# Silu of z in a stretch of its own at step 17, and gcn, mamba and gate outputs laid out as 128 rows and column halves of 64

## The chip, the cores and the metric

One NeuronCore of one Trainium2 chip runs the whole program in one launch. The metric is device time in microseconds. An execution is profiled apart from the timed ones; its busy times, waits and order of work are what the views show. PE is the matmul engine (PEld its weight loads), DVE, ACT and POOL the three elementwise engines, SP the engine that issues most transfers.

## What is computed

32 sequences of 256 tokens with 192 features pass an embedding with a trace memory, a fixed attention, a feed-forward part, the block this change is about, and a mixture of 8 experts. The block, cut to what matters (`xn` is the layer norm of `x`):

```python
x_gcn = xn @ gcn_w + gcn_b + conv(xn, conv_w, 7 taps) + conv_b
xm, z = split(xn @ m_in_w)
xm = silu(causal_conv4(xm) + m_conv_b)
dt, B, C = split(xm @ m_xproj_w); dt = softplus(dt @ m_dt_w + m_dt_b)
h_t = exp(dt * A) * h_(t-1) + dt * B * xm      # 384 channels x 16 states
y = (sum_n(h * C) + m_D * xm) * silu(z)
x_mamba = y @ m_out_w
gate = sigmoid(x_gcn @ gate_gcn_w + x_mamba @ gate_mamba_w + biases)
fused = gate * x_gcn + (1 - gate) * x_mamba
out = layernorm(fused @ out_w + out_b + x)
```

## The kernel before

The engines' programs are written out by hand; every order in them is the order of the code, and semaphores (`Event`) tie them. There are stages: A (embedding), setup (`setup_pe`, products such as L1035), B (attention and feed-forward), C (the block above), D (routing and experts). Only stage C and its loads change.

Stage C walks over 16 blocks of 512 tokens (two sequences). A block has 24 steps, one for each of 6 tiles (64 channels of 384) times 4 groups of states. Step k of a block `i`: ACT writes the decays (`decay`, L1484 and L1499) to PSUM, POOL makes the driving term (`dbx_step`, L803), DVE scans (`scan_dve`, L1957) and multiplies with C (`product_dve`, L1965), PE adds up the states with four products of 32 output rows side by side (`state_sum`, L1294). ACT's decay k+2 waits for DVE's product k, so ACT has two steps of lead.

All the rest of a block is laid between these steps, at fixed places in `body_pe`, `body_act`, `body_dve` and `body_gp`: the front of block i+1 (transposes, `conv_in`, `x_proj` L1211 at step 12, `dt_proj` L1218 at step 14, `z_proj` L1202 and L1204 at steps 20, 21 and 0) and the back of block i-1: `mamba_out` (L1257) at steps 3 and 5, `gate_pe` (L1270) at 7 and 9, tanh at 11, the fuse on POOL at 14, `out_pe` (L1280) at 17, then on DVE at step 18 `out_dve` (L1908 and on), between scan 18 and product 18. Block i's own `gcn` (L1234, 22 products) is spread over steps 16 to 23 by the table `GCN_AT`. ACT at step 11:

```python
                if k == 11:
                    if front:
                        xm_silu_act(act, i + 1, 1 - j)
                    z_silu_act(act, i)
                    if back:
                        tanh_act(act, i - 1)
                    exp_ln_table(act)
                    if front:
                        low_act(act, i + 1)
```

`low_act` (L1580) copies the rows of `x_proj`, which waits for the silu of x (L1569). Silu and tanh need one table of ACT, exp and ln another.

The 192 features of x_gcn, x_mamba and the gate lie as two halves of 96 rows by 512 tokens: `xg`, `xmb` and `gate` are [96, 2, 512], each half from one product group of 96 output rows into bank 7. `xmb` has a 97th row of ones in its second half, against which `wout` has the output bias.

Of the kernel before, what the change touches and what calls it, by code (L numbers as in the profile page):

```python
# [19 lines left out]
ACT = mybir.ActivationFunctionType  # L20
# [5 lines left out]
P = 128  # L26
# [25 lines left out]
LOW = D - P  # L52
# [50 lines left out]
def build(nc, d, out):  # L103
    ctx = ExitStack()
    with ctx:  # L105
# [60 lines left out]
        wgg = sb("wgg", [KP, KT, D])  # L166
        wgm = sb("wgm", [KP, KT, D])
        wout = sb("wout", [KP + 1, KT, D])
# [3 lines left out]
        gcb, cvb = vc[0:KP, 4:6], vc[0:KP, 6:8]  # L172
        ggb, gmb = vc[0:KP, 8:10], vc[0:KP, 10:12]
        cw = vc[:, 12:24].rearrange("p (a b) -> p a b", b=CTAPS)
        cb, dskip = vc[:, 24:27], vc[:, 30:33]
        xgb, gateb = vc[0:KP, 34:36], vc[0:KP, 36:38]
# [143 lines left out]
        xg = carve(KP, KT, BT)  # L320
        xmb = carve(KP + 1, KT, BT)
# [9 lines left out]
        gate = xnC.rearrange("p t f -> p (t f)")[0:KP, :].rearrange("p (k t) -> p k t", k=KT)  # L331
# [60 lines left out]
        mo_kept = event("mamba_out_kept", KT)  # L392
        gt_ready = event("gate_ready", KT)
# [199 lines left out]
        def _(sp):  # L593
# [40 lines left out]
            sp.dma_start(vc[0:KP, 4:12], d["vc_fm"]).then_inc(s_wc, 16)  # L634
# [14 lines left out]
            sp.wait_ge(s_wc, 16 * 44)  # L649
# [163 lines left out]
        def diff_gp(gp, i):  # L813
# [4 lines left out]
            nc.gpsimd.tensor_tensor(xg, xg, xmb[0:KP], ALU.subtract).then_inc(diff.sem, 1)  # L818

        def fuse_gp(gp, i):  # L820
# [4 lines left out]
            nc.gpsimd.tensor_tensor(xmb[0:KP], gate, xmb[0:KP], ALU.add).then_inc(fuse.sem, 1)  # L825
# [395 lines left out]
        def gcn(pe, i, j, a, b, front=True):  # L1221

            for n in range(a, b):
# [6 lines left out]
                elif r == 0:  # L1230
# [3 lines left out]
                last = nc.tensor.matmul(ps[0:KP, 7, :], wconv[0:rows, r, m * KP:(m + 1) * KP],  # L1234
                                        xnT[j][0:rows, k, :, tap:tap + SEQ], start=(r == 0), stop=(r == CPROD - 1))
# [11 lines left out]
        def mamba_out(pe, i, j, m, more=True):  # L1247
# [8 lines left out]
            for k in range(DT3):  # L1256
                last = nc.tensor.matmul(ps[0:KP, 7, :], wmo[:, k, m * KP:(m + 1) * KP], xm[j][:, k, :],  # L1257
                                        start=(k == 0), stop=(k == DT3 - 1))
# [1073 lines left out]
```

## Time and profile before

| | before |
|---|---|
| runs | 3239.39, 3243.87, 3247.99 us, median 3243.87 |
| profiled execution | 3240.44 us, of which the span of the trace 3238.4 |
| granted clock, mean over the span | 0.88 |
| busy over the span | PE 2764.7, DVE 1875.0, POOL 1765.3, ACT 1561.1 us |
| stage C, from about 700 to 2345 us | half of the span |

The granted clock is a share of PE's 2.4 GHz. A busy time over the whole span mixes stages with different limits, so it says little here; the views are read by stage. Times in rows are in us from the start of the span, a duration stands behind the start.

### The profile page before, as it was taken

To read this page: it belongs to the slowest core of one execution; us is meant where nothing else is said; L and a number is where in the kernel's file an instruction comes from. 1 tells how busy PE (TensorE), PEld (TensorE's weight loads), DVE (VectorE), ACT (ScalarE), POOL (GpSimd) and SP (SyncE) were. 2 spreads that over 40 slices of the span, in tenths; PEclk is the share of its full clock that TensorE was granted. 3 is DMA by queue.
4 is the path that set the end of the run, shared out by engine and by line. 5 is a ranking of instruction groups with operands and counts; after the bars stand their busy time and mean duration, and the time that the engine had idled before them with its cause. 6 is when DMAs were issued, how large, how long until landed. Compare 5 with 4: busy or idle time off the path is not lost. (4 is left out here: it accounts for less than half of the span.)

```text
span 3238.4 us, 48883 instructions
## 1 busy us (share of the span) xinstructions
PE 2764.7 (85%) x13980; PEld 1704.5 (53%) x13981; DVE 1875.0 (58%) x3023; ACT 1561.1 (48%) x3501; POOL 1765.3 (55%) x1031
## 2 busy tenths in 40 slices
PE   4779999966889889889889888986666599999998
PEld 4557777742233323333323333332255599999998
DVE  2322233315999999999999999999577411111111
ACT  1202322224776776776776776776333223323332
POOL 5401111105777888887878887888367533333333
PEclk8759999987889899889889889888855699999999
DMA  4310000003333223333223333322042577777775
GB/s 120 96 36 13 15 15 15 10 15 107 116 101 113 95 91 111 111 111 111 95 88 105 111 111 111 104 96 89 16 144 97 140 164 160 162 164 162 161 164 114
DMA packets 169127, 320.36 MB, mean 99 GB/s; under 512 B 27716, under 2 KB 108189, under 8 KB 168774
## 3 DMA queue, kind: packets, MB, share of 16 engines
q1 hardware_dynamic: 140230, 286.95, 29.7%
q0 software_dynamic: 28800, 32.40, 5.9%
q14 instruction: 70, 0.57, 0.1%
q8 instruction: 27, 0.44, 0.1%
HBM read 247.28 MB, written 59.49 MB: 95 GB/s over the span
## 5 line engine op out<-in xcount | busy, mean ns | idle before, releaser
L1957 DVE TENSOR_TENSOR_SCAN ps<-ps,arena 128x1024 f32<-128x1024 f32 x384 | 878.2, 2287 | 100.1 <-ACT ps L1499 82.2
L803 POOL TENSOR_TENSOR arena<-arena 128x1024 f32<-128x1024 f32 x336 | 786.0, 2358 | 63.0 <-DMA arena<-u_scratch 29.9
L1499 ACT ACTIVATE ps<-arena,nega 128x255 f32<-128x255 f32 x1536 | 634.4, 458 | 2.8 <-DMA arena<-dt_scratch 2.8
L1965 DVE TENSOR_TENSOR arena<-ps,arena 128x1024 f32<-128x1024 f32 x384 | 469.3, 1222 | 11.2
L739 POOL DMA_INDIRECT out_dram<-arena x136 | 212.0, 1559 | 465.3 <-DVE arena L2002 329.3
L976 PE MATMUL ps<-arena 96*128 96x128 f32 x3264 | 388.4, 276 | 0.0
L976 PEld LDWEIGHTS ps<-arena 96*128 96x128 f32 x3264 | 384.2, 193 | 0.0
L1294 PE MATMUL ps<-arena,fold 128*32 128x256 f32 x3072 | 269.1, 438 | 125.5 <-DVE arena L1965 123.5
L1234 PE MATMUL ps<-arena,wconv 128*96 128x512 f32 (+1 forms) x704 | 369.1, 657 | 1.9 <-ACT arena L1598 1.9
L2002 DVE TENSOR_SCALAR arena<-ps,arena 128x192 f32<-128x192 f32 x136 | 56.8, 418 | 513.7 <-PE ps L992 513.7
L1441 ACT ACTIVATE arena<-ps 128x768 f32<-128x768 f32 x136 | 110.2, 810 | 454.0 <-PE ps L976 454.0
L992 PE MATMUL ps<-arena 128*128 x1632 | 287.4, 326 | 0.0
L1294 PEld LDWEIGHTS ps<-arena,fold 128*32 128x32 f32 x3072 | 69.9, 116 | 411.4 <-DVE arena L1965 285.3
L1186 PE MATMUL ps<-arena,wcx 128*128 128x512 f32 x576 | 274.3, 613 | 6.2 <-ACT arena L1555 3.4
L992 PEld LDWEIGHTS ps<-arena 128*128 128x128 f32 x1632 | 261.8, 190 | 0.0
L760 POOL TENSOR_TENSOR arena<-arena,exps_half 128x4 f32<-128x4 f32 x32 | 32.4, 1012 | 384.6 <-DVE arena L1840 384.6
L1234 PEld LDWEIGHTS ps<-arena,wconv 128*96 128x96 f32 (+1 forms) x704 | 112.6, 177 | 214.6 <-issue 200.8
L1484 ACT ACTIVATE ps<-arena 128x4 f32<-128x4 f32 x384 | 64.6, 168 | 316.4 <-DVE arena L1965 315.6
L1186 PEld LDWEIGHTS ps<-arena,wcx 128*128 128x128 f32 x576 | 105.7, 192 | 146.1 <-issue 131.9
L1856 DVE TENSOR_TENSOR arena<-arena,ps 128x768 f32<-128x768 f32 x16 | 15.2, 953 | 277.5 <-PE ps L1106 277.5
L1128 PE MATMUL ps<-arena 96*128 96x512 f32 x384 | 170.0, 592 | 1.1 <-ACT arena L1459 1.1
L729 POOL DMA_INDIRECT slots_scratch<-arena x128 | 127.6, 997 | 41.5 <-issue 41.2
(262 smaller groups left out, 3956.6 us busy)
## 6 DMA issues: line engine op xcount, KB each, us to landing
arena<-w_dram SPq DMA_DIRECT2D x136, 576.0 KB, 4.9
arena<-dt_scratch SPq DMA_DIRECT2D x96, 512.0 KB, 3.9
arena<-u_scratch SPq DMA_DIRECT2D x96, 512.0 KB, 5.1
arena<-bc_scratch SPq DMA_DIRECT2D x120, 256.0 KB, 3.8
arena<-slots_scratch SPq DMA_DIRECT2D x136, 97.0 KB, 3.5
dt_scratch<-arena SPq DMA_DIRECT2D x96, 128.0 KB
u_scratch<-arena SPq DMA_DIRECT2D x96, 128.0 KB
out_dram<-H SPq DMA_DIRECT2D x16, 384.0 KB, 2.6
```

Source lines behind the costliest of these rows:

```text
L729: gp.indirect_dma_start(out=slots, out_offset=bass.IndirectOffsetOnAxis(ap=slots_i[j][:, k, t:t + 1], axis=0), in_=send[j][:, t, k, :], in ...
L739: gp.indirect_dma_start(out=out, out_offset=bass.IndirectOffsetOnAxis(ap=tok_s[j], axis=0), in_=ys[j], in_offset=None, compute_op=ALU.add) ...
L803: nc.gpsimd.tensor_tensor(quarters(hb[k % HRING]), quarters(ub[q % 2]), state_row(Bb[j][m], k), ALU.mult)\
L976: last = nc.tensor.matmul(ps[:, 2 * j + f // 3, (f % 3) * P:(f % 3 + 1) * P], w, xT[j][:, k, :], start=(k == 0), stop=(k == KT - 1))
L992: ins = nc.tensor.matmul(ps[:, 5 + h, 0:D], hTs[h][:, f, :], w, start=(f == 0), stop=(f == FT - 1))
L1128: last = nc.tensor.matmul(ps[:, 6 + f % 2, :], w0[:, k, f * P:(f + 1) * P], x2T[:, k, :], start=(k == 0), stop=(k == KT - 1))
L1186: last = nc.tensor.matmul(ps[:, 5 + f, :], wcx[:, r, f * P:(f + 1) * P], xnT[j][0:P, k, :, tap:tap + SEQ], start=(r == 0), stop=(r == CTAP ...
L1234: last = nc.tensor.matmul(ps[0:KP, 7, :], wconv[0:rows, r, m * KP:(m + 1) * KP], xnT[j][0:rows, k, :, tap:tap + SEQ], start=(r == 0), stop ...
L1294: last = nc.tensor.matmul(ps[32 * s:32 * s + 32, 4, t0:t0 + SEQ], fold[:, :], quarter(hb[k % HRING], s), start=(m == 0), stop=(m == GROUPS ...
L1499: last = nc.scalar.activation(quarter(buf, s)[:, 1:SEQ], quarter(dtb[q % 2], s)[:, 1:SEQ], ACT.Exp, scale=nega[:, c:c + 1])
L1957: V.tensor_tensor_scan(out=da, data0=da, data1=buf, initial=0.0, op0=ALU.mult, op1=ALU.add).then_inc(scan.sem, 1)
L1965: V.tensor_tensor(quarters(hb[k % HRING]), quarters(decay_buf(k)), state_row(Cb[j][k % GROUPS], k), ALU.mult).then_inc(hc.sem, 1)
```

## The change

Silu of z leaves step 11 and gets its own place at step 17, after decay 19, with its own two table loads (silu's and back to exp's). The layout of 192 features becomes 128 rows by 512 tokens, and the other 64 rows of the two sequences above each other as 128 rows by 256 tokens: `xg`, `xmb` and `gate` are [128, 768]. So the second half of a product group is two products of 64 output rows and 256 columns, in the upper and lower half of bank 7. The gate's products have the 64-row part as operand and so come on 128 or on 64 rows; the first half waits once in its middle for its own first sum. The output product takes a bias product of one row, one on 128 and one on 64 rows for each of four token tiles.

```diff
-        xg = carve(KP, KT, BT)
-        xmb = carve(KP + 1, KT, BT)
+        xg = carve(P, BT + SEQ)
+        xmb = carve(P, BT + SEQ)
...
-            for dst, name in ((wconv, "wconv"), (wxp, "wxp"), (wmo, "wmo"), (wgg, "wgg"), (wgm, "wgm")):
+            for dst, name in ((wconv, "wconv"), (wxp, "wxp"), (wmo, "wmo")):
                 sp.dma_start(dst[:, :, :], d[name]).then_inc(s_wc, 16)
-            sp.dma_start(wout[0:KP, :, :], d["wout"]).then_inc(s_wc, 16)
-            sp.dma_start(wout[KP:KP + 1, 1, :], d["outb"].rearrange("(o f) -> o f", o=1)).then_inc(s_wc, 16)
+            for dst, name in ((wgg, "wgg"), (wgm, "wgm"), (wout, "wout")):
+                sp.dma_start(dst[0:KP, 0, :], d[name][:, 0, :]).then_inc(s_wc, 16)
+                sp.dma_start(dst[KP:P, 0, :], d[name][0:P - KP, 1, :]).then_inc(s_wc, 16)
+                for h in range(2):
+                    sp.dma_start(dst[LOW * h:LOW * (h + 1), 1, :], d[name][P - KP:KP, 1, :]).then_inc(s_wc, 16)
...
+            sp.dma_start(b1row[:, :], d["outb"].rearrange("(o f) -> o f", o=1)).then_inc(s_wc2, 16)
...
-                last = nc.tensor.matmul(ps[0:KP, 7, :], wconv[0:rows, r, m * KP:(m + 1) * KP],
-                                        xnT[j][0:rows, k, :, tap:tap + SEQ], start=(r == 0), stop=(r == CPROD - 1))
+                flags = dict(start=(r == 0), stop=(r == CPROD - 1))
+                if m == 0:
+                    last = nc.tensor.matmul(ps[:, 7, :], wconv[0:rows, r, 0:P], xnT[j][0:rows, k, :, tap:tap + SEQ],
+                                            **flags)
+                else:
+                    for h in range(SPB):
+                        last = nc.tensor.matmul(ps[LOW * h:LOW * (h + 1), 7, 0:SEQ], wconv[0:rows, r, P:D],
+                                                xnT[j][0:rows, k, h, tap:tap + SEQ], **flags)
...
-            ops = [(w, x[0:KP], k) for w, x in ((wgg, xg), (wgm, xmb)) for k in range(KT)]
-            for n, (w, x, k) in enumerate(ops):
-                last = nc.tensor.matmul(ps[0:KP, 7, :], w[:, k, m * KP:(m + 1) * KP], x[:, k, :],
-                                        start=(n == 0), stop=(n == 3))
+            half = lambda h: slice(LOW * h, LOW * (h + 1))
+            cols = lambda h: slice(h * SEQ, (h + 1) * SEQ)
+            ops = ((wgg, xg), (wgm, xmb))
+            if m == 0:
+
+                for h, (w, x) in enumerate(ops):
+                    if h == 1:
+                        last.then_inc(gt_rows.sem, 1)
+                        pe.wait_ge(gt_rows.sem, gt_rows.at(i))
+                    nc.tensor.matmul(ps[:, 7, :], w[:, 0, 0:P], x[:, part(0)], start=(h == 0), stop=False)
+                    for n, (w, x) in enumerate(ops):
+                        last = nc.tensor.matmul(ps[:, 7, cols(h)], w[half(h), 1, 0:P], x[half(h), part(1)],
+                                                start=False, stop=(h == 1 and n == 1))
+            else:
+                for n, (w, x) in enumerate(ops):
+                    for h in range(SPB):
+                        nc.tensor.matmul(ps[half(h), 7, 0:SEQ], w[:, 0, P:D], x[:, cols(h)], start=(n == 0), stop=False)
+                    for h in range(SPB):
+                        last = nc.tensor.matmul(ps[half(h), 7, 0:SEQ], w[half(h), 1, P:D], x[half(h), part(1)],
+                                                start=False, stop=(n == 1))
...
             for t in range(TPB):
-                for k in range(KT):
-                    last = nc.tensor.matmul(tile_in(5, t), xmb[0:KP + k, k, t * P:(t + 1) * P], wout[0:KP + k, k, :],
-                                            start=(k == 0), stop=(k == KT - 1))
+                h, at = t // 2, BT + t % 2 * P
+                rows = slice(LOW * h, LOW * (h + 1))
+                nc.tensor.matmul(tile_in(5, t), ones[:, :], b1row[:, :], start=True, stop=False)
+                nc.tensor.matmul(tile_in(5, t), xmb[:, t * P:(t + 1) * P], wout[:, 0, :], start=False, stop=False)
+                last = nc.tensor.matmul(tile_in(5, t), xmb[rows, at:at + P], wout[rows, 1, :], start=False, stop=True)
             last.then_inc(out_ready.sem, 1)
...
                 if k == 11:
                     if front:
                         xm_silu_act(act, i + 1, 1 - j)
-                    z_silu_act(act, i)
                     if back:
                         tanh_act(act, i - 1)
                     exp_ln_table(act)
                     if front:
                         low_act(act, i + 1)
+                if k == 17:
+                    z_silu_act(act, i)
+                    exp_ln_table(act)
...
-            V.memset(xmb[KP:KP + 1, 1, :], 1.0)
```

`mamba_out` changes as `gcn` does; the loads of the vector constants are split in the same way, the elementwise operations on `xg`, `xmb` and `gate` take the new shapes (128x768 for 96x1024; the copies out of bank 7 take 128x512 and 128x256 for twice 96x512), and the waits count 55 and 5 loads for 44 and 4.

On PE, step 17 of a middle block, with the state sums of steps 16 and 17 around it (fold), gcn (wconv) and the out product (wout). Before:

```order
L1234 MATMUL ps<-arena,wconv 96x512 x4
L766 REGISTER_ALU
L1294 MATMUL ps<-arena,fold 32x256 x4
L1277 ISA
L1280 MATMUL ps<-wout,arena 128x192 x8
L1234 MATMUL ps<-arena,wconv 96x512 x2
```

Now:

```order
L1245 MATMUL ps<-arena,wconv 128x512 x4
L775 REGISTER_ALU
L1332 MATMUL ps<-arena,fold 32x256 x4
L1313 ISA
L1317 MATMUL ps<-b1row,ones 128x192
L1318 MATMUL ps<-wout,arena 128x192
L1319 MATMUL ps<-wout,arena 128x192
...
L1245 MATMUL ps<-arena,wconv 128x512 x2
```

The eight products are twelve, the three kinds in turn, four times; the place is the same.

On ACT, steps 17 and 18 of a middle block: the decays (L1484, L1499) for step 19 and step 20. Before:

```order
L1484 ACTIVATE ps<-arena 128x4
L1499 ACTIVATE ps<-arena,nega 128x255 x4
L766 REGISTER_ALU
L1484 ACTIVATE ps<-arena 128x4
L1499 ACTIVATE ps<-arena,nega 128x255 x4
L1628 ACTIVATE arena<-arena 128x4
```

Now:

```order
L1522 ACTIVATE ps<-arena 128x4
L1537 ACTIVATE ps<-arena,nega 128x255 x4
L1612 ACT_TABLE_LOAD
L1612 ACTIVATE arena<-arena 128x1536
L1542 ACT_TABLE_LOAD
L775 REGISTER_ALU
L1522 ACTIVATE ps<-arena 128x4
L1537 ACTIVATE ps<-arena,nega 128x255 x4
L1669 ACTIVATE arena<-arena 128x4
```

Two loads and silu of z stand between the two decays.

## Rows read from the trace of the kernel before

**Rows 1.** Windows, all engines: busy us (instructions) per engine, PEclk, DMA share, GB/s

```profile
780.00:2280.00 1500.00, 1304.14 (x5341) 454.45 (x5334) 1395.60 (x1109) 1065.73 (x2622) 1219.53 (x583) 0.89 0.31 104
```

**Rows 2.** Waits of DVE in blocks 1 to 14: total us, times, longest

```profile
DVE ps L1957 <- ACT ps L1499: 73.6, 39, 4.0
```

**Rows 3.** Timeline of DVE: start, us, line, op, [idle before <-releaser]

```profile
1399.44 2.30 DVE L1957 TENSOR_TENSOR_SCAN ps<-ps,arena 128x1024 f32<-128x1024 f32 x1 [3.99 <-ACT ps L1499]
...
1411.55 2.29 DVE L1957 TENSOR_TENSOR_SCAN ps<-ps,arena 128x1024 f32<-128x1024 f32 x1
...
1417.21 1.36 DVE L1908 SCALAR_TENSOR_TENSOR arena<-H,arena,ps 128x192 f32<-128x192 f32 x4
...
1452.19 2.30 DVE L1957 TENSOR_TENSOR_SCAN ps<-ps,arena 128x1024 f32<-128x1024 f32 x1 [0.90 <-ACT ps L1499]
...
1477.92 2.30 DVE L1957 TENSOR_TENSOR_SCAN ps<-ps,arena 128x1024 f32<-128x1024 f32 x1 [0.67 <-ACT ps L1499]
```

**Rows 4.** Timeline of ACT, the same two blocks

```profile
1421.05 0.18 ACT L1484 ACTIVATE ps<-arena 128x4 f32<-128x4 f32 x1 [4.15 <-DVE arena L1965]
...
1489.78 1.48 ACT L1574 ACTIVATE arena<-arena 128x1536 f32<-128x1536 f32 x1
...
1492.22 1.28 ACT L1504 ACT_TABLE_LOAD   x1
1493.51 0.59 ACT L1580 ACTIVATE PT<-ps 44x512 f32<-44x512 f32 x1
```

**Rows 5.** Timeline of PE, the same two blocks

```profile
1413.25 2.88 PE L1280 MATMUL ps<-wout,arena 96*128 96x192 f32 x16
1415.97 1.88 PE L1234 MATMUL ps<-arena,wconv 128*96 128x512 f32 x4
...
1425.36 1.13 PE L1202 MATMUL ps<-arena,wz_wdt 128*128 128x512 f32 x2
1426.42 1.12 PE L1204 MATMUL ps<-arena,wz_wdt 64*128 64x512 f32 x2
...
1433.83 3.68 PE L1234 MATMUL ps<-arena,wconv 128*96 128x512 f32 x8
1437.44 0.64 PE L1294 MATMUL ps<-arena,fold 128*32 128x256 f32 x8
...
1471.77 1.96 PE L1270 MATMUL ps<-arena,wgg 96*96 96x512 f32 x4
...
1475.28 2.74 PE L1186 MATMUL ps<-arena,wcx 128*128 128x512 f32 x6
...
1489.95 2.77 PE L1211 MATMUL ps<-arena,wxp 128*44 128x512 f32 x6 [0.22 <-ACT arena L1569]
```

**Rows 6.** Timeline of PE, block 0, the x_proj products

```profile
816.15 4.47 PE L1211 MATMUL ps<-arena,wxp 128*44 128x512 f32 x6 [1.82 <-ACT arena L1569]
```

**Rows 7.** Windows of L1035 (setup), then of L1218 (step 14): PE, PEld, PEclk

```profile
176.00:180.00 4.00, 4.00 (x14) 3.46 (x13) 0.50 0.28 4
...
1494.20:1495.50 1.30, 1.30 (x3) 0.62 (x4) 1.00 0.00 0
1495.50:1497.50 2.00, 2.00 (x4) 0.47 (x2) 0.63 0.00 0
```

**Rows 8.** Timelines: scan 17 (DVE) and the out product (PE), blocks 3 and 8

```profile
1122.56 2.28 DVE L1957 TENSOR_TENSOR_SCAN ps<-ps,arena 128x1024 f32<-128x1024 f32 x1
...
1123.69 2.88 PE L1280 MATMUL ps<-wout,arena 96*128 96x192 f32 x16
...
1603.99 2.29 DVE L1957 TENSOR_TENSOR_SCAN ps<-ps,arena 128x1024 f32<-128x1024 f32 x1
...
1606.75 2.88 PE L1280 MATMUL ps<-wout,arena 96*128 96x192 f32 x16
```

**Rows 9.** Waits of the SP queue around the setup: total us, times, longest

```profile
SPq L529 <- POOL arena L886: 25.8, 1, 25.8
```

**Rows 10.** Timeline of PE, the tail of stage C, the out product

```profile
2328.56 4.68 PE L1280 MATMUL ps<-wout,arena 96*128 96x192 f32 x16 [6.90 <-DVE arena L1927]
```

More of the change, by code:

```diff
@@ L633, in _ @@
             sp.dma_start(fold[:, :], d["pick"][0:32, :].unsqueeze(1).broadcast_to([32, 4, 32])).then_inc(s_wc, 16)
-            sp.dma_start(vc[0:KP, 4:12], d["vc_fm"]).then_inc(s_wc, 16)
+            for rows, c, src in ((slice(0, KP), 4, d["vc_fm"][:, 0::2]), (slice(KP, P), 4, d["vc_fm"][0:P - KP, 1::2]),
+                                 (slice(0, LOW), 5, d["vc_fm"][P - KP:KP, 1::2]),
+                                 (slice(LOW, P), 5, d["vc_fm"][P - KP:KP, 1::2])):
+                sp.dma_start(vc[rows, c:12:2], src, allow_slow_non_contiguous=True).then_inc(s_wc, 16)
             sp.dma_start(vc[:, 12:33], d["vc_ch"]).then_inc(s_wc, 16)
@@ L824, in fuse_gp @@
             gp.wait_ge(fuse.sem, fuse.at(i, 1))
[L825 removed]
+            nc.gpsimd.tensor_tensor(xmb, gate, xmb, ALU.add).then_inc(fuse.sem, 1)
         def u_gp(gp, i, j, f):
@@ L1256, in mamba_out @@
             for k in range(DT3):
-                last = nc.tensor.matmul(ps[0:KP, 7, :], wmo[:, k, m * KP:(m + 1) * KP], xm[j][:, k, :],
-                                        start=(k == 0), stop=(k == DT3 - 1))
+                flags = dict(start=(k == 0), stop=(k == DT3 - 1))
+                if m == 0:
+                    last = nc.tensor.matmul(ps[:, 7, :], wmo[:, k, 0:P], xm[j][:, k, :], **flags)
+                else:
+                    for h in range(SPB):
+                        last = nc.tensor.matmul(ps[LOW * h:LOW * (h + 1), 7, 0:SEQ], wmo[:, k, P:D],
+                                                xm[j][:, k, h * SEQ:(h + 1) * SEQ], **flags)
             last.then_inc(mo_ready.sem, 1)
@@ L1597, in gcn_act @@
                 act.wait_ge(fuse.sem, fuse.at(i - 1))
-            nc.scalar.activation(xg[:, m, :], ps[0:KP, 7, :], ACT.Identity, bias=xgb[:, m:m + 1])\
+            nc.scalar.activation(xg[:, part(m)], ps[:, 7, part(0) if m == 0 else slice(0, SEQ)], ACT.Identity,
+                                 bias=xgb[:, m:m + 1])\
                 .then_inc(gcn_kept.sem, 1)
@@ L1604, in mo_act @@
                 act.wait_ge(out_ready.sem, out_ready.at(i - 1))
-            nc.scalar.activation(xmb[0:KP, m, :], ps[0:KP, 7, :], ACT.Copy).then_inc(mo_kept.sem, 1)
+            nc.scalar.activation(xmb[:, part(m)], ps[:, 7, part(0) if m == 0 else slice(0, SEQ)], ACT.Copy)\
+                .then_inc(mo_kept.sem, 1)
         def gate_act(act, i, m, front=True):
@@ L1612, in gate_act @@
                     act.wait_ge(xnT_ready.sem, xnT_ready.at(i + 2))
-            nc.scalar.activation(gate[:, m, :], ps[0:KP, 7, :], ACT.Identity, scale=0.5, bias=gateb[:, m:m + 1])\
+            nc.scalar.activation(gate[:, part(m)], ps[:, 7, part(0) if m == 0 else slice(0, SEQ)], ACT.Identity,
+                                 scale=0.5, bias=gateb[:, m:m + 1])\
                 .then_inc(gt_kept.sem, 1)
@@ L1621, in half_act @@
             act.wait_ge(gt_tanh.sem, gt_tanh.at(i))
-            nc.scalar.activation(gate, gate, ACT.Identity, scale=0.5, bias=half[0:KP, :]).then_inc(gt_half.sem, 1)
+            nc.scalar.activation(gate, gate, ACT.Identity, scale=0.5, bias=half).then_inc(gt_half.sem, 1)
         def rs_x_act(act, i, j):
@@ L1926, in fuse_dve @@
             dve.wait_ge(fuse.sem, fuse.at(i, 1))
-            V.tensor_tensor(xmb[0:KP], gate, xmb[0:KP], ALU.add).then_inc(fuse.sem, 1)
+            V.tensor_tensor(xmb, gate, xmb, ALU.add).then_inc(fuse.sem, 1)
         def tail_dve(dve, i):
```

31 lines of the change are left out of this document (18 added, 13 removed).

## The prediction

> **What bounds the kernel now.** I read the windows by stage first. Stages A and B and the expert stage have the same operations before and after; the change lies in stage C, from about 700 to 2345 us. [rows 1] show that stage's body: DVE is busy 1395.60 of 1500 us, PE 1304.14, the others less. So DVE's own work is the floor, and whatever makes DVE wait is paid in full. The waits of DVE [rows 2] give the rest: 73.6 us in 39 waits for ACT's decays, and next to nothing for the others. The timeline of DVE over one block [rows 3] places them. I call the scans (L1957) by their step: scan 14 of block 6, at 1399.44, waits 3.99 us, and so does that of every block from 1 to 14; scans 3 and 10 of block 7, at 1452.19 and 1477.92, wait 0.90 and 0.67. Of the 73.6 us, 14 times 3.99 is 55.9; the other 17.7 are about 1.3 a block: 0.8 at step 3 and 0.45 at step 10 on average.
>
> Step 14 waits because ACT runs silu of x, silu of z, tanh, two table loads and the copy of the x_proj rows between two decays [rows 4]. Step 10 waits because ACT stands before the gate product of PE, which ends at 1475.28 [rows 5]. PE is behind there: nothing in rows 5 or beside them shows it idle before that product.
>
> **Silu of z.** Taking it out of step 11 shortens ACT's stretch by about 1.4 us (the row at 1489.78). But the copy at 1493.51 needs x_proj, whose three products start at 1489.95 and take 2.77 us [rows 4, 5]: it can start at 1492.76 at best, 0.75 sooner. That holds if x_proj runs at full clock. Today PE comes to it out of continuous work (idle 0.22). In block 0, which lacks the previous block's products, PE stood idle 1.82 us first, x_proj took 4.47, and the copy waited for it [rows 6]. With the cheaper products below PE will stand about 1.7 us before x_proj. So step 14 lies between -0.75 and +0.95 (that is 4.47 less 2.77, less 0.75); I take +0.1, since the idle time is nearest to block 0's.
>
> At step 17 the change adds two loads of 1.28 (the row at 1492.22) and the silu of 1.48 (the row at 1489.78): 4.04 us behind decay 19. ACT stands idle there today, 4.15 us before decay 20 [rows 4], so it costs nothing; POOL's product with silu of z comes two steps later. Block 0 has no out product in step 18, so DVE gets there sooner: about +0.7 once. The loads in the rows follow the activation before them with no gap. The Trainium skill, "ScalarE: Activation LUTs", section "What ACT_TABLE_LOAD costs", counts 1.28 us of load and 1.38 of drain for each switch; by it the stretch would be 6.8 us and decay 20 would come 0.8 us too late where DVE isn't held up otherwise. The trace shows no such drain.
>
> **Products in column halves.** A product of 512 columns costs 0.90 us: eight records (two a product) start at 1433.83 and the next work at 1437.44 [rows 5]. Two 64-wide products of 256 columns stand side by side; that this works is seen in the state sums, four abreast in 0.64. I take 0.45 to 0.57 a pair, 0.5. Then the second half of gcn (11 products), mamba_out (3) and gate (4) fall to about half: gcn saves 4.4 us of PE in steps 20 to 23, where nothing waits for PE, and mamba_out 1.2 before the gate product.
>
> **Changes of row height.** z_proj has one product on 128 rows, the next on 64. Their starts, 1425.36 and 1426.42 [rows 5], are 1.06 apart where 0.90 is the price without a change of height. So a change costs 0.15. The first gate half now has four such changes and a wait for its own sum in the middle: 3.51 becomes 3.6 + 0.6 + 0.2 = 4.4. It starts 1.4 sooner, so ends about 0.5 sooner: step 10 gains some 0.35 on average. The second gate half drops from 3.6 to 2.3.
>
> **The out product is the large term.** Today it is 8 products of 192 columns in 2.72 us (1413.25 to 1415.97), 0.34 each [rows 5]. Now it is 12: for each token tile one on 1 row (the bias), one on 128, one on 64. All twelve change the height: 12 x (0.34 + 0.15) = 5.9 us. No row shows a change between 1 and 128 rows; its bounds are 0 (12 x 0.34 = 4.1) and, from z_proj, 0.15. The Trainium skill, "TensorEngine Tiling (Array Packing)", section "Key Properties", says of every change of tiling mode that it drains the engine, heights of 32 rows too; that speaks for the upper bound, and lowers the chance of the rival "tiles are free" below.
>
> Then the clock. In the setup, products on 64 rows (L1035) kept PE busy for all of 176 to 180 us, and the granted clock stayed at 0.50, the lower of its two levels (1.2 of 2.4 GHz) [rows 7]. In step 14 the products have 13 rows (L1218); there it fell, to a mean of 0.63 over 1495.5 to 1497.5, after PE had been at them for 1.3 us at full clock and with PE still busy [rows 7]. Two thirds of the out product are of that kind, with gaps between. I expect the clock to fall inside it, and the last 4 of 12 to run at half: 8 x 0.49 + 4 x 0.98 = 7.8 us. Bounds: 5.9 (never falls) and 11.8 (low throughout). The Trainium skill, "TensorE: Matmul & The Clock Gate", Part 1, says that activity releases the throttle and idle gaps bring it back; by that rule an engine kept at work would hold 2.4 GHz here and the term would be 5.9. This is the first rival.
>
> DVE needs the out product 5.66 us after scan 17 starts (1417.21 against 1411.55, [rows 3]). The out product starts between 1.13 and 2.76 after that scan (least and most of the 15 blocks that have one, [rows 8]), 2.2 on average. So DVE waits 2.2 + 7.8 + 0.15 (the tail of the last record) - 5.7 = 4.4 us in step 18, against 0.05 now. Behind it stand product 18, decay 20 and everything after. Of this, step 3 gives back about 0.7 of its 0.8, since it waits for POOL's tail, which hangs on transfers started before step 18.
>
> **Small terms.** 8 added SP transfers for the three weights and 3 for the vectors: SP stands 25.8 us idle behind them [rows 9], nothing. The added load of the out bias at the head of stage C is one small transfer behind four, and a memset of DVE goes there: nothing. POOL's and ACT's gate operations shrink by a quarter, hidden except in the tail. The last block: step 18 like the others, +4.4, step 14 -1.6 (no x_proj there), -0.1 for the rest: +2.7. The tail after it is serial: the out product takes 4.68 us at mostly low clock [rows 10] and becomes about 11, the halves of mamba_out and gate and the shorter ACT and DVE operations give back 3.4: +3.
>
> **The sum.** Per block 4.4 - 0.7 - 0.35 + 0.1 = 3.45, 14 blocks: +48. Block 0 +0.7, last +2.7, tail +3: +54. The profiled execution took 3240.4 us, so 3294.8; the median of the runs, 3243.9, is 3.4 higher. I say 3295.
>
> **The rivals.** First, the clock holds through the out product: DVE waits 2.2 + 5.9 + 0.15 - 5.7 = 2.55; per block 1.6, 14 blocks +22, the rest +1: 3264. For: PE is not idle. Against: [rows 7]. Second, on the other side, tiles are free (a change of height costs nothing at small products): out takes 4.1, DVE waits 0.75 in step 18, step 3 gives 0.5 of it back, step 10 gives 0.35 and step 14 its full 0.75 if x_proj keeps the clock: -0.85 x 14 = -12, the rest -5: about 3223. It decides for faster where the out product stays under about 4.8 us. Against it stands z_proj's 1.06. With x_proj slow as in block 0 the same case gives 3235, no change. By the page's drain of the loads it would lose 0.8 a block more, which also ends at no change. Third, the clock stays low through all of out: 11.8 us, 7.5 a block, about 3350.
>
> **How the numbers follow.** Forecast 50%, its own range 3278 to 3325. The clock holds 22%. Tiles free 15%, two thirds of it faster. Low throughout 7%. Terms that cancel to no change 6%. About 0.3% (10 us) is what a measurement tells from no change. Slower by more: 50 + 22 + 7 less the edge of the second case = 77%; same 12%; faster 11%. Range: 3240 to 3332, which leaves out most of the free case, the low-throughout case and the tails.
>
> **What would show it.** Before the first operation of DVE's out step (now L1908) a wait of 3 to 5 us a block; the out product's records at 0.49 and 0.98 a product and a granted clock of 0.50 inside it; the wait before scan 14 between 3.2 and 5; scan 10's gone or small; scan 3's near 0.1; ACT's silu of z between decays 19 and 20 without anyone waiting. It is wrong if the out product takes under 5 us, or if step 18 has no wait.

## The result, and the profile after

The changed kernel takes 3287.93 us (median of 4 runs, 3287.39 to 3291.79), the kernel before beside it 3241.91 (3239.39 to 3247.99). The ratio is 1.0146, 95% interval 1.0132 to 1.0161: slower by 46 us, clear of the interval, as forecast (3295, range 3240 to 3332). Three single executions in the groups below took far longer (6819.8 and 6019.46 us of the kernel before, 3681.38 us of bank_gcn_later) and are in no ratio.

| | before | after |
|---|---|---|
| profiled execution, us | 3240.44 | 3288.34 |
| span of its trace, us | 3238.4 | 3286.4 |
| mean granted clock | 0.881 | 0.866 |
| a block, first scan to first scan, mean of blocks 2 to 13, us | 96.40 | 98.99 |

In the names of after, the scan is L2000 with its decay L1537, DVE's out step begins at L1951, and the out products are L1317 (bias, 1 row), L1318 (128 rows) and L1319 (64 rows). The waits of DVE from 860 to 2240 us (total us, times, longest):

```profile
DVE arena L1951 <- PE ps L1319: 59.2, 14, 4.6
DVE ps L2000 <- ACT ps L1537: 58.3, 42, 3.4
```

The first line was not there before. The second was 73.6 in [rows 2]. So DVE waits 59.2 us more for the out product and 15.3 less for decays. The timeline of DVE in blocks 6 and 7 of after shows where, to be read beside [rows 3]:

```profile
1410.96 2.30 DVE L2000 TENSOR_TENSOR_SCAN ps<-ps,arena 128x1024 f32<-128x1024 f32 x1 [3.37 <-ACT ps L1537]
...
1423.07 2.29 DVE L2000 TENSOR_TENSOR_SCAN ps<-ps,arena 128x1024 f32<-128x1024 f32 x1
...
1433.13 1.39 DVE L1951 SCALAR_TENSOR_TENSOR arena<-H,arena,ps 128x192 f32<-128x192 f32 x4 [4.31 <-PE ps L1319]
...
1467.41 2.30 DVE L2000 TENSOR_TENSOR_SCAN ps<-ps,arena 128x1024 f32<-128x1024 f32 x1 [0.33 <-ACT ps L1537]
...
1492.72 2.30 DVE L2000 TENSOR_TENSOR_SCAN ps<-ps,arena 128x1024 f32<-128x1024 f32 x1 [0.48 <-ACT ps L1537]
```

These are scan 14 (3.37, before 3.99), scan 17, the out step (4.31, before 0), scan 3 (0.33) and scan 10 (0.48). The out product that this step waited for, on PE:

```profile
1424.62 0.59 PE L1317 MATMUL ps<-b1row,ones 1*128 1x192 f32 x2
1425.13 0.59 PE L1318 MATMUL ps<-wout,arena 128*128 128x192 f32 x2
1425.66 0.59 PE L1319 MATMUL ps<-wout,arena 64*128 64x192 f32 x2
...
1428.25 0.65 PE L1318 MATMUL ps<-wout,arena 128*128 128x192 f32 x2
1428.83 1.01 PE L1319 MATMUL ps<-wout,arena 64*128 64x192 f32 x2
1429.77 1.00 PE L1317 MATMUL ps<-b1row,ones 1*128 1x192 f32 x2
1430.70 1.01 PE L1318 MATMUL ps<-wout,arena 128*128 128x192 f32 x2
1431.64 1.01 PE L1319 MATMUL ps<-wout,arena 64*128 64x192 f32 x2
1432.57 3.41 PE L1245 MATMUL ps<-arena,wconv 128*128 128x512 f32 x4
```

A row here is one product (two records). Read the distance between starts: 0.51 to 0.58 for the first eight, 4.21 us in all, then 0.93 for the last four, and 7.95 us from the first to the next work. The windows of the same stretch (length, then busy us and instructions of PE, PEld, DVE, ACT and POOL, then PEclk, DMA share, GB/s) show why the last four are slow:

```profile
1427.00:1428.00 1.00, 1.00 (x5) 0.56 (x4) 1.00 (x1) 1.00 (x4) 1.00 (x2) 1.00 0.59 225
1428.00:1429.00 1.00, 1.00 (x5) 0.49 (x5) 0.82 (x1) 0.98 (x3) 1.00 (x1) 0.83 0.52 194
1429.00:1430.00 1.00, 1.00 (x3) 0.56 (x4) 0.00 (x0) 0.99 (x2) 1.00 (x2) 0.50 0.27 96
```

PE is busy for all of each window, and the granted clock goes from 1.00 (2.4 GHz) to 0.50 (1.2 GHz).

ACT around silu of z at its new place (step 17), to be read beside [rows 4]:

```profile
1428.42 1.28 ACT L1612 ACT_TABLE_LOAD   x1
1429.72 1.48 ACT L1612 ACTIVATE arena<-arena 128x1536 f32<-128x1536 f32 x1
1431.22 1.28 ACT L1542 ACT_TABLE_LOAD   x1
1436.99 0.18 ACT L1522 ACTIVATE ps<-arena 128x4 f32<-128x4 f32 x1 [4.49 <-DVE arena L2008]
```

4.08 us from the first row to the end of the second load, no drain between them, and then ACT still stands idle 4.49 us before decay 20. (That idle time is long because DVE stands before the out product; silu_only below shows the same place without that wait.) The Trainium skill, "ScalarE: Activation LUTs", section "What ACT_TABLE_LOAD costs", counts a drain of 1.38 beside each load of 1.28; this trace agrees with the load and shows no drain. The first half of gate, and x_proj, on PE, beside [rows 5]:

```profile
1485.83 1.13 PE L1297 MATMUL ps<-arena,wgg 128*128 128x512 f32 x2
1486.88 0.70 PE L1299 MATMUL ps<-arena,wgg 64*128 64x256 f32 x2
1487.42 0.59 PE L1299 MATMUL ps<-arena,wgm 64*128 64x256 f32 x2
1488.07 1.12 PE L1297 MATMUL ps<-arena,wgm 128*128 128x512 f32 x2
...
1490.18 2.84 PE L1195 MATMUL ps<-arena,wcx 128*128 128x512 f32 x6
...
1405.67 2.77 PE L1220 MATMUL ps<-arena,wxp 128*44 128x512 f32 x6 [1.50 <-ACT arena L1607]
```

The half takes 4.35 us (1485.83 to 1490.18), and x_proj, in the block before, keeps full clock (2.77) though PE stood idle 1.50 before it.

### The profile page after: what moved, and what is told of

Its sections match the earlier page's. It is cut to its first block and busy times, and to the rows that moved or that the text cites. A ratio compares the mean times of both kernels' runs of the same rounds, so it can differ in the third digit from the quotient of the medians.

```text
span 3286.4 us, 50463 instructions
## 1 busy us (share of the span) xinstructions
PE 2756.3 (84%) x14748; PEld 1733.9 (53%) x14749; DVE 1875.7 (57%) x3022; ACT 1587.7 (48%) x3533; POOL 1741.2 (53%) x1031
## 5 line engine op out<-in xcount | busy, mean ns | idle before, releaser
L2000 DVE TENSOR_TENSOR_SCAN ps<-ps,arena 128x1024 f32<-128x1024 f32 x384 | 878.2, 2287 | 85.0 <-ACT ps L1537 66.1
L1537 ACT ACTIVATE ps<-arena,nega 128x255 f32<-128x255 f32 x1536 | 634.5, 459 | 3.0 <-DMA arena<-dt_scratch 3.0
L2008 DVE TENSOR_TENSOR arena<-ps,arena 128x1024 f32<-128x1024 f32 x384 | 469.3, 1222 | 11.2
L1245 PE MATMUL ps<-arena,wconv 128*128 128x512 f32 (+1 forms) x352 | 218.0, 759 | 0.0
L1899 DVE TENSOR_TENSOR arena<-arena,ps 128x768 f32<-128x768 f32 x16 | 15.3, 954 | 277.5 <-PE ps L1115 277.5
L2036 DVE COPY arena<-arena 128x1 f32<-128x1 f32 x136 | 20.4, 150 | 261.5 <-DMA out_dram<-arena 246.2
```

What stands on the lines that cost most here:

```text
L1245: last = nc.tensor.matmul(ps[:, 7, :], wconv[0:rows, r, 0:P], xnT[j][0:rows, k, :, tap:tap + SEQ], **flags)
L1537: last = nc.scalar.activation(quarter(buf, s)[:, 1:SEQ], quarter(dtb[q % 2], s)[:, 1:SEQ], ACT.Exp, scale=nega[:, c:c + 1])
L2000: V.tensor_tensor_scan(out=da, data0=da, data1=buf, initial=0.0, op0=ALU.mult, op1=ALU.add).then_inc(scan.sem, 1)
L2008: V.tensor_tensor(quarters(hb[k % HRING]), quarters(decay_buf(k)), state_row(Cb[j][k % GROUPS], k), ALU.mult).then_inc(hc.sem, 1)
```

## The experiments

Two tables first, since all runs are read by them. "vs before" is the ratio to the kernel before on the same chip, with its 95% interval. Most intervals are 2 to 3 thousandths wide, so two runs that differ by 2 to 4 us can't be told apart by them.

| run | us, median | vs before |
|---|---|---|
| silu_only | 3234.28 | 0.9973 (0.9963 to 0.9984) |
| layout_only | 3293.49 | 1.0157 (1.0143 to 1.0171) |
| out_by_height | 3231.98 | 0.9970 (0.9959 to 0.9982) |
| out_no_bias | 3234.33 | 0.9977 (0.9967 to 0.9986) |
| out_bank | 3233.73 | 0.9974 (0.9963 to 0.9984) |
| bias_four_times | 3340.58 | 1.0304 (1.0288 to 1.0320) |
| bias_128 | 3250.99 | 1.0025 (1.0015 to 1.0034) |
| gate_padded | 3231.42 | 0.9966 (0.9952 to 0.9979) |
| gcn_later | 3218.45 | 0.9923 (0.9909 to 0.9937) |
| gcn_17 | 3235.38 | 0.9974 (0.9963 to 0.9986) |
| silu_gcn_later | 3230.50 | 0.9962 (0.9949 to 0.9974) |
| bank_gcn_later | 3230.41 | 0.9964 (0.9951 to 0.9977) |

Idle time of DVE before its scans 3, 10 and 14 and in step 18, and the length of a block, as the mean of blocks 2 to 13 in the DVE timeline of each profile (us). "Sum" leaves scan 14 out. Each row is of one profiled execution; those of gcn_later (3212.25 us), gcn_17 (3229.20) and out_no_bias (3230.20) are the fastest of their runs, 4 to 6 us below their medians. Waits under 0.15 us are not counted.

| run | step 18 | scan 3 | scan 10 | sum | scan 14 | block |
|---|---|---|---|---|---|---|
| before | 0.06 | 0.83 | 0.48 | 1.37 | 3.99 | 96.40 |
| after | 4.25 | 0.32 | 0.46 | 5.03 | 3.36 | 98.99 |
| silu_only | 0 | 1.22 | 0.26 | 1.48 | 3.36 | 95.61 |
| layout_only | 4.30 | 0.32 | 0.44 | 5.06 | 3.79 | 99.53 |
| out_by_height | 0.39 | 0.54 | 0.58 | 1.51 | 3.36 | 95.55 |
| out_no_bias | 0.59 | 0.37 | 0.55 | 1.51 | 3.36 | 95.57 |
| out_bank | 0.44 | 0.79 | 0.52 | 1.75 | 3.35 | 95.82 |
| bias_four_times | 7.32 | 0.32 | 0.63 | 8.27 | 3.36 | 102.37 |
| bias_128 | 1.90 | 0.33 | 0.75 | 2.98 | 3.36 | 97.03 |
| gate_padded | 0.50 | 0.63 | 0.14 | 1.27 | 3.64 | 95.53 |
| gcn_later | 0.04 | 0.63 | 0.03 | 0.70 | 3.36 | 94.54 |
| gcn_17 | 1.48 | 0.33 | 0 | 1.81 | 3.36 | 95.74 |
| silu_gcn_later | 0 | 0.74 | 0.56 | 1.30 | 3.36 | 95.57 |
| bank_gcn_later | 0 | 1.04 | 0.62 | 1.66 | 3.36 | 95.53 |

### One part at a time

**silu_only**: the kernel before with

```diff
                 if k == 11:
...
-                    z_silu_act(act, i)
...
+                if k == 17:
+                    z_silu_act(act, i)
+                    exp_ln_table(act)
```

> The kernel before, with only silu of z and its table load moved from step 11 to step 17. Theory A (the loss of the change is DVE's wait for the out product in step 18, and the move of silu is a gain by itself): the wait of scan 14 falls from 3.99 to about 3.25 us a block, step 18 stays at 0, silu of z at step 17 holds nobody up; 14 x 0.75 = 10 us faster, about 3231 us, ratio 0.997. Rival B (the move of silu costs: two more table loads in step 17 push decay 20 late, or x_proj now starts after PE has stood idle and runs at half clock, 4.47 instead of 2.77 us): a wait of 1 us or more at step 20 or a wait of scan 14 of 4.5 to 5, so 3250 us or more.

Measured 3234.28. Theory A held at the place it names: scan 14 waits 3.36, step 18 nothing. Rival B is out: the clock held through x_proj in every block, in block 0 after 1.75 us of idle time. Of the 0.63 that scan 14 gives, 0.39 comes back at scan 3, and 0.22 leaves scan 10.

**layout_only**: the changed kernel with these lines moved back.

> The changed kernel with silu of z back at step 11. Theory A: step 18 waits 4.2 us a block as in the changed kernel, scan 14 waits about 3.9 again instead of 3.3; 14 x 0.65 = 9 us slower than the changed kernel, about 3297 us, ratio to the kernel before 1.017. Rival B (silu's move carries the loss): near the kernel before, 3245 us, with no wait in step 18.

Measured 3293.49: theory A, rival B out. The two parts nearly add up: the layout costs 51 us without silu's move (3293.5 against 3242.4) and 54 with it (3287.9 against 3234.3); silu's move gives 8 and 6.

### The out products

**out_by_height**: the out step of the changed kernel with its 12 products in another order.

```diff
             for t in range(TPB):
-                nc.tensor.matmul(tile_in(5, t), ones[:, :], b1row[:, :], start=True, stop=False)
-                nc.tensor.matmul(tile_in(5, t), xmb[:, t * P:(t + 1) * P], wout[:, 0, :], start=False, stop=False)
+                nc.tensor.matmul(tile_in(5, t), ones[:, :], b1row[:, :], start=True, stop=False,
...
+            for t in range(TPB):
+                nc.tensor.matmul(tile_in(5, t), xmb[:, t * P:(t + 1) * P], wout[:, 0, :], start=False, stop=False,
...
+            for t in range(TPB):
...
+                last = nc.tensor.matmul(tile_in(5, t), xmb[rows, at:at + P], wout[rows, 1, :], start=False, stop=True,
```

> The changed kernel with the same 12 products of the out step in another order: the four on 1 row, then the four on 128 rows, then the four on 64 rows, so 3 changes of row height where there were 12. Theory A (the height changes cost about 0.15 us each at full clock, and the time they add lets the clock fall inside the step): 12 x 0.34 + 3 x 0.17 = 4.6 us for the out products instead of 7.95, the wait of step 18 falls from 4.2 to 0.8 us, step 3 takes some 0.5 of that back; about 3245 us. Rival C (it is the number of products on few rows that brings the clock down, and changes of height cost nothing): the four on 1 row come first and the clock falls early, so the out products take 7 to 8 us as now, and the time stays near 3288.

Measured 3231.98. (This kernel's result lacks part of the output bias. Two token tiles share a PSUM bank, and here the second starts its sum before the first is done; that the start discards the bias of the first is the likely reason. Its instructions are all there, so its times can be read.) The timeline of PE:

```profile
1408.39 1.56 PE L1315 MATMUL ps<-b1row,ones 1*128 1x192 f32 x8
1409.88 1.57 PE L1318 MATMUL ps<-wout,arena 128*128 128x192 f32 x8
1411.38 0.93 PE L1323 MATMUL ps<-wout,arena 64*128 64x192 f32 x8
1412.24 1.99 PE L1245 MATMUL ps<-arena,wconv 128*128 128x512 f32 x4
```

3.85 us instead of 7.95 for the same 12 products, at a clock of 1.00. Four products and one change take 1.49 and 1.50: 4 x 0.34 + 0.13. So of the 5.2 us by which the step grew over the 2.72 of before, the order costs 4.1 and the four products more cost 1.1. Rival C is out. The expected 4.6 was too high because the four on 64 rows take 0.86 together, 0.22 each. The expected time (3245) was too high by more than that: its sum also left out what silu's move gives.

**out_no_bias**: the first product of each tile removed, so the output bias is left out.

> The changed kernel without the four products on 1 row that add the output bias: the bias is left out of the result. Eight products remain, each on another height than the one before. Theory A: 8 x 0.52 = 4.2 us if the clock holds, 5.0 if it falls for the last two; the wait of step 18 is 0.4 to 1.2 us, step 3 gets its wait back; 3242 to 3255 us. Rival C (height changes cost nothing): 8 x 0.34 = 2.7 us, no wait in step 18, about 3233 us.

Measured 3234.33, step 18 waits 0.59. The eight products start 0.52 apart, 1.04 a tile (4.17 us in all, at a clock of 1.00), as theory A has it; 0.34 each, rival C, is out. The time by itself would speak for C's 3233. It lies below A's 3242 because A's sum left silu's gain out (8 us by silu_only); the products decide, not the time.

**out_bank**: the order by height with the arithmetic whole.

```diff
+            for h in range(SPB):
+                pair = ps[:, 5 + h, 0:2 * D].rearrange("p (a d) -> p a d", a=2)
+                nc.tensor.matmul(pair, ones[:, :], b1row[:, :].unsqueeze(1).broadcast_to([1, 2, D]),
+                                 start=True, stop=False, skip_group_check=True)
...
+            for t in (0, 2, 1, 3):
```

> The changed kernel with the out products in order of height, and the bias as one product of 384 columns on 1 row for each pair of token tiles, since two tiles share a PSUM bank; then four on 128 rows, then four on 64 rows whose row halves alternate. The arithmetic is whole. Theory A: same columns and as many changes of height as in the order by height before, so the out products take 3.7 to 4.0 us, step 18 waits 0.3 us, the time is about 3231. Rival C (few rows bring the clock down early, the two wide products being more of it in a row): the clock falls inside the step, 6 us or more, a wait of 2 us, 3265.

Measured 3233.73, out products 3.83 us in its PE timeline (1409.74 to 1413.57). This is the change as proposed, with the loop of the out step reordered and its four bias products merged into two wide ones: 54 us below the changed kernel, and the same as silu_only, so the new layout in this order neither costs nor gives. Rival C is out.

### What brings the clock down

**bias_four_times**: out_bank with the loop over the two wide bias products run four times.

> The kernel of the run out_bank with each of its two bias products on 1 row issued four times over (the result is the same, since each starts the sum anew): 5.4 us of products on 1 row in a stretch without a change of height, then 2.4 us on 128 and 64 rows. Theory E (work on few rows brings the clock down by itself, with or without changes of height): the clock falls about 4 us into it, the out products take 10 us or more, step 18 waits 6 us or more, 3315 us or above. Rival F (the changes of height, and the gaps they leave, bring it down): 8 us in all, step 18 waits 4.2 us, about 3288, with the clock at 1.00 through the step.

Measured 3340.58, step 18 waits 7.32. The timeline of PE and the windows (PE, PEclk, DMA share, GB/s):

```profile
1443.03 6.44 PE L1317 MATMUL ps<-b1row,ones 1*128 1x384 f32 x16
1449.40 2.93 PE L1320 MATMUL ps<-wout,arena 128*128 128x192 f32 x8
1452.26 1.65 PE L1325 MATMUL ps<-wout,arena 64*128 64x192 f32 x8
1453.84 2.10 PE L1245 MATMUL ps<-arena,wconv 128*128 128x512 f32 x4
```

```profile
1446.00:1447.00 1.00, 1.00 (x4) 1.00 0.45 144
1447.00:1448.00 1.00, 1.00 (x4) 0.64 0.27 90
1448.00:1449.00 1.00, 1.00 (x3) 0.50 0.26 70
```

The clock falls inside the stretch of products on 1 row, at about 1447.3, 4.3 us after its start, with PE busy throughout and no change of height in it, and everything on 128 and 64 rows behind it runs at half. Rival F had 1.00 here and is out. Theory E, which had the fall about 4 us into the stretch and 6 us or more in step 18, holds.

**bias_128**: the changed kernel's own order, with the bias as a row of a block of 128 rows that is zero elsewhere.

```diff
-                nc.tensor.matmul(tile_in(5, t), ones[:, :], b1row[:, :], start=True, stop=False)
+                nc.tensor.matmul(tile_in(5, t), onesP[:, :], b1P[:, :], start=True, stop=False)
```

> The changed kernel in its own order of the out products, with the four bias products on 128 rows (a row of the bias and 127 rows of zeros) instead of 1 row: still 12 products, 8 changes of height instead of 12. Theory E (few rows bring the clock down): only the four products on 64 rows are left of that kind, the clock holds, 12 x 0.34 + 8 x 0.15 = 5.3 us, step 18 waits 1.4 us, about 3246. Rival F (changes of height bring it down): 8 changes, it falls for the last two or three products, 6.3 us, step 18 waits 2.3, about 3260. If neither changes anything (it is the count of 12 products), 3288.

Measured 3250.99, between E's 3246 and F's 3260, and step 18 waits 1.90, between their 1.4 and 2.3; what decides is the clock. Waits of DVE, and one window in the middle and one at the end of the out products (1414.38 to 1419.85, 5.47 us):

```profile
DVE arena L1956 <- PE ps L1324: 26.3, 14, 2.3
```

```profile
1416.00:1417.00 1.00, 1.00 (x6) 0.67 (x5) 1.00 (x2) 0.55 (x3) 1.00 (x1) 1.00 0.96 324
...
1419.00:1420.00 1.00, 1.00 (x6) 0.55 (x5) 0.00 (x0) 0.99 (x2) 1.00 (x2) 1.00 0.28 73
```

Eight changes of height, and the clock is 1.00 in every window of the six from 1414 to 1420. So it is not the changes that bring it down here: with the same order and the bias on 128 rows it holds, and with products on 1 row alone it fell. 5.47 less 12 x 0.34 leaves 1.39 for 8 changes, 0.17 each.

### Towards a version that beats both

**gate_padded**: out_bank, and in the first gate half the four products on 64 rows replaced by four on 128 whose other 64 weight rows are zero.

```diff
-                    if h == 1:
-                        last.then_inc(gt_rows.sem, 1)
-                        pe.wait_ge(gt_rows.sem, gt_rows.at(i))
...
+                    for h, wz in enumerate((w[:, 1, 0:P], wlow[:, n, :])):
+                        last = nc.tensor.matmul(ps[:, 7, cols(h)], wz, x[:, part(1)],
```

> The kernel of the run out_bank with the first half of the gate product on 128 rows throughout: its four products on 64 rows get weights whose other 64 rows are zero, and the wait in the middle goes. Theory A: the first gate half falls from 4.35 to 3.6 us, the wait of scan 10 from about 0.6 to 0 or 0.1, so 7 us faster than out_bank, about 3224. Rival D (what step 10 gives back is taken by step 3 or step 18, where DVE waits for something else anyway): no more than 2 us faster than out_bank.

Measured 3231.42, 2.3 below out_bank where theory A had 7: rival D. The half takes 3.55 us in the PE timeline (1374.17 to 1377.72), scan 10 loses 0.38 of its wait, and the block gets 0.29 shorter. In two of the twelve blocks scan 14 waited 5.07 and 5.04: PE had stood idle 2.23 and 2.02 us before x_proj, and its three products took 4.47 and 4.44 instead of 2.77. That is not what holds the block up: blocks 7 to 12, without it, take 95.3 to 95.6 each.

**gcn_later**: gate_padded, and

```diff
-GCN_AT = {16: 4, 17: 2,
+GCN_AT = {16: 2, 17: 4,
```

> The kernel of the run gate_padded with two of the four gcn products of step 16 issued behind the out products, in step 17. In that run the wait of scan 10 was gone, but the out products came later (2.0 to 2.5 us after scan 17) and step 18 waited 0.5 to 0.9 us. Theory A: they follow the gcn products of step 16, which take 1.3 us each at half clock, so they start 2.7 us sooner at most; their clock is then low for the first part, so they end about 1 us sooner, step 18 waits nothing; 15 x 0.7 = 10 us faster than gate_padded at best, and step 3 takes half of it: about 3225. Rival D (the total stays, since POOL's tail and the transfers behind it end step 3's wait whatever PE does): 3230 or more.

Measured 3218.45, ratio 0.9923: 25 us below the kernel before, 69 below the changed one, and the fastest of all. The out products start 0.13 to 0.71 us after scan 17 (blocks 1 to 14) where they started 1.2 to 2.5 after it, and in 12 of these 14 blocks step 18 waits for nothing:

```profile
1398.64 0.99 PE L1339 MATMUL ps<-arena,fold 128*32 128x256 f32 x8
1399.56 1.55 PE L1317 MATMUL ps<-b1row,ones 1*128 1x384 f32 x4
1401.04 1.57 PE L1320 MATMUL ps<-wout,arena 128*128 128x192 f32 x8
1402.54 0.92 PE L1325 MATMUL ps<-wout,arena 64*128 64x192 f32 x8
1403.39 3.71 PE L1249 MATMUL ps<-arena,wconv 128*128 128x512 f32 x8
```

```profile
1404.61 1.37 DVE L1958 SCALAR_TENSOR_TENSOR arena<-H,arena,ps 128x192 f32<-128x192 f32 x4
```

The gain is larger than either theory had it. In the other two blocks step 18 waits 0.29 and 0.24, and the clock tells why: it fell behind the products on 1 row, with PE busy, while the work was on 128 rows.

```profile
1209.72 1.55 PE L1317 MATMUL ps<-b1row,ones 1*128 1x384 f32 x4 [0.28 <-DVE arena L1942]
1211.21 2.51 PE L1320 MATMUL ps<-wout,arena 128*128 128x192 f32 x8
```

```profile
1211.00:1212.00 1.00, 1.00 (x5) 0.80 (x5) 0.96 (x2) 0.06 (x1) 1.00 (x2) 0.84 1.05 404
1212.00:1213.00 1.00, 1.00 (x5) 1.00 (x4) 1.00 (x1) 0.00 (x0) 1.00 (x1) 0.50 0.80 297
```

PE had stood idle 2.37 and 2.65 us between its work of the 10 us before. So sorting by height makes the fall rare, not impossible: in out_by_height, out_bank, gate_padded and bank_gcn_later the clock held in all 15 blocks that have this step, here in 12 fully.

**gcn_17**: none of the gcn products in step 16, six in step 17.

> As gcn_later, with none of the gcn products in step 16: the out products come right behind PE's idle time, start before scan 17 and run at half clock throughout. Theory A: 7.4 to 8 us at half clock from about 1 us before scan 17, so DVE waits 1 to 1.5 us in step 18, no better than gate_padded: 3230 to 3236. Rival G (PE starts them early enough, 3 us before scan 17): no wait in step 18, about 3225.

Measured 3235.38. The start that theory A expected, before scan 17, can't be: the out products stand in the program behind the state sum of step 16. They start 0.14 after scan 17, and now follow 2.89 us of idle time and one state sum, with the clock at half (the wide bias products take 2.92 instead of 1.55), so step 18 waits 1.48: theory A's time and wait, with another start. The two gcn products ahead of them in gcn_later bring the clock up for them.

**silu_gcn_later** and **bank_gcn_later**: the same shift in silu_only and in out_bank.

> The kernel of the run silu_only (the layout of before, silu of z at step 17), with the same shift of two gcn products behind the out products. It tells whether the new layout has any part in the gain of gcn_later. Theory H (the layout carries part of it, by the 4.4 us of PE a block that the column halves save and by the cheaper gate): silu_only has no wait in step 18 to lose and keeps its waits of 0.6 us at step 10 and 1.1 at step 3, so about 3234, as silu_only. Rival I (the shift alone does it, by letting the out products and POOL's tail come earlier, whatever the layout): about 3220.

> The kernel of the run out_bank (height changes and the wait in the middle kept in the first gate half) with the same shift of two gcn products. Theory H: step 18's wait of 0.5 us goes, step 10 keeps its 0.8 of wait, so 3233.7 - 14 x 0.5 = 3227, between out_bank and gcn_later. Rival I (the shift alone does it): 3219, as gcn_later, and padding the gate is worth nothing.

Measured 3230.50 and 3230.41. The shift alone (rival I) is out both times: it gives 4 and 3 us, padding alone gives 2, both at the edge of what these runs tell apart, and the shift on top of padding 13 (the kernel before, run beside each, differs by up to 1.6 us between them). The column of sums speaks against an accident: in before, silu_only, out_by_height, out_no_bias, out_bank, gate_padded and the two last runs the waits of step 18, scan 3 and scan 10 differ one by one but come to 1.3 to 1.75 us together, and the block to 95.5 to 95.8 wherever silu is moved. A likely reading is that something else turns over every 95.5 us there, and DVE's saved wait returns elsewhere. It gave way, to 94.5, only with the gate short and the out products early and at full clock; gcn_17 has the first two, with the clock at half, and a block of 95.74.

What that something is stays open. A candidate is POOL's loop, which waits in its own order for the second half of gate. Waits of POOL, of bank_gcn_later, then gcn_later, then gate_padded:

```profile
POOL arena L827 <- PE ps L1306: 88.1, 15, 8.2
```

```profile
POOL arena L831 <- PE ps L1307: 71.3, 15, 5.0
```

```profile
POOL arena L831 <- PE ps L1307: 72.4, 15, 5.1
```

From the first to the second they fall by 17 us, about 1.1 a block, as the block does (0.99). But gate_padded has nearly the same wait as gcn_later, and its block is 95.53. So this wait falls with the shorter gate, not with the block, and doesn't point at the loop.

## Why the prediction was right

The direction, the place and the main term were as written, and the time 7 us under the forecast. That it came so near is in part luck: over 14 blocks scan 14 was forecast about 10 us too high and step 18's wait 3, and 6 more went in small terms that no step had; against that, scans 3 and 10 gave back 3 and 5 less than forecast, and the last block and the tail cost 4 more. By its own steps, per block, mean of blocks 2 to 13:

| step | predicted | measured |
|---|---|---|
| out products | 7.8 us, clock falls for the last four | 7.95 in block 5, falls at the eighth or ninth |
| wait in step 18 | 4.4 | 4.25, less 0.06 before |
| scan 3 gives back | 0.7 | 0.51 |
| scan 10 gives back | 0.35 | 0.02 |
| scan 14 | +0.1 | -0.63 |
| a block | +3.45 | +2.59 |

The steps make +3.03; the rest is 0.24 of small waits that went and 0.2 of DVE's own work. DVE's idle time went from 5.77 to 8.57 us a block.

**The out products** were the right large term, and its two parts are now shown apart. A change of height costs 0.13 to 0.19 us at full clock: 1.49 for four products and a change, 5.47 for twelve with eight, 4.21 for the first eight here with a change at each. The prediction took 0.15. The Trainium skill, "TensorEngine Tiling (Array Packing)", section "Key Properties", says that each change of mode drains the engine; the runs agree that each change costs, and give these prices. That it is a drain they don't show. The fall of the clock goes with the work on 1 row: with such products all through the step it fell; with none (bias_128, out_no_bias) it held, over 5.5 and 4.2 us with eight changes; with 1-row products alone it fell without a single change between them; with 1.5 us of them at the head (out_by_height, out_bank) it held, though not in two blocks of gcn_later. Whether the products on 64 rows take part was not separated. The first rival was that the clock holds because PE is busy. A rule to that end stands in the Trainium skill, "TensorE: Matmul & The Clock Gate", Part 1 (activity lifts the throttle, idle gaps bring it back). In bias_four_times the rows say otherwise: PE busy 1.00 of each window, and 0.50 granted.

**Scan 14** was the step that failed, by 0.7 us a block. The prediction took x_proj between 2.77 and 4.47, near the end of block 0, because PE would stand idle before it. It did, 1.50 us, and x_proj took 2.77 in all 15 blocks, also in block 0. The copy then waits 0.97 for it and most of the gain of an earlier copy arrives, 0.63 of the 0.75 that the prediction named as its bound. The fear had its ground, only not here: gate_padded shows both, 4.47 after 2.23 us of idle time in one block and 2.77 after 2.23 in the next, and in out_by_height's block 0 it is 2.77 after 2.93, so the length of the idle time alone does not decide. (One rival was also mis-added: free tiles with x_proj slow as in block 0, +0.95 a block, come to 3247 and not 3235; both are no change.)

**Scan 10** failed by 0.33. The first gate half took 4.35 and the second 2.33, as predicted (4.4 and 2.3). In block 7, the one of [rows 5], the first began 1.16 us sooner against DVE (2.24 after product 7's start at 1483.59, before 3.40 after 1468.37) rather than 1.4, since it stands behind the state sum of step 7, and scan 10's wait fell from 0.67 to 0.48. But the average before was 0.48, because blocks that waited long at scan 3 did not wait at scan 10 (2.13 and 0 in block 3, 1.67 and 0.14 in block 11). Now scan 3 hardly waits and scan 10 waits 0.42 to 0.57 in every block from 2 to 12. The prediction took the two waits as independent.

**Silu at step 17** cost DVE nothing in blocks 1 to 14, and POOL's waits name it (L1612) once, for 2.2 us, in the last block. Block 0 was 0.5 us shorter where +0.7 was forecast: its wait of 0.85 at scan 20 came as said (0.7), but its scan 14 went from 4.93 to 3.23.

**The last block and the tail** were mis-sized the other way: +10.1 us, forecast +5.7. Block 15, from its first scan to its last, is 4.6 longer (forecast 2.7): step 18 waits 5.26, not 4.4, and scan 10 waits 4.32 where it waited 1.91. In the tail the out products take 11.2 us as forecast (about 11), all at half clock. But what was to give back 3.4 gave 0.5: from the start of mamba_out to that of out it is 21.52 us (2348.22 to 2369.74) where it was 22.02 (2306.54 to 2328.56). The first half of mamba_out ran at half clock, 5.49 us where it took 2.82 before; PE had stood idle 4.01 us ahead of it, before 2.21. That is 2.7 of the 2.9 that were not given back:

```profile
2348.22 5.49 PE L1274 MATMUL ps<-arena,wmo 128*128 128x512 f32 x6 [4.01 <-POOL arena L820]
2354.39 1.51 PE L1277 MATMUL ps<-arena,wmo 128*64 128x256 f32 x12 [0.69 <-ACT arena L1644]
```

The sum of measured parts, block 0 -0.5, blocks 1 to 14 +37.9, the last and the tail +10.1, the head and the stages behind +0.5, is the 48.0 by which the spans differ. The forecast's +54 had 48 in the blocks and 6 outside.

## What to carry over

Order small products by their row height before you count them: with three changes instead of twelve the same twelve products took 3.85 us instead of 7.95, and in out_bank, with the whole arithmetic, that turned a loss of 46 us into a gain of 8, which is the gain of silu's move. Don't put a bias on the array as products on one row inside a stretch that somebody waits for; if it must be there, make it few and wide and follow it with full-height work. And where one wait's removal returns as another of the same size, suspect a loop that several engines close, and try two of the changes in one run: here 2 us and 3 us alone became 15 together, though the loop itself was not found.

## What the runs showed of the hardware

- The granted clock fell from 1.00 to 0.50 while PE was busy without a gap, in products on 1 row (bias_four_times, at about 1447.3), and rose to 1.00 within PE's later work on 128 rows (1454 to 1455 a mean of 0.94). It can also fall in work on 128 rows that follows products on 1 row and idle time (gcn_later, a mean of 0.84 from 1211 to 1212 and 0.50 in the next window, PE busy 1.00 in both).
- A change of row height costs 0.13 to 0.19 us a product of 192 columns at full clock, and by the same subtraction 0.25 at half (0.93 apart, less 2 x 0.34).
- Four products on 64 rows, two on each half of the rows and each half with a PSUM bank of its own, took 0.86 us together (0.85 in out_bank), where four on 128 rows took 1.36 and a change. That they overlap is the likely reason; it was not tried alone.
- A pair of 64-wide products of 256 columns, one on each column half, takes 0.49 us (four pairs of gcn, 16 records, in 1.95), and 0.58 with a change of height at each (four pairs of gate in 2.33, 1493.52 to 1495.85); one product of 512 columns takes 0.90.
- In out_by_height, where two unfinished sums with a start each share a PSUM bank, part of the bias is missing from the result; in out_bank, with one start a bank, the result is whole. Which tiles lost it was not read.
